# Expert, second attention and gated MLP stages: order of the first products and of the weight splits

**Profile.** One profiled execution on the slowest core, in us unless ns is written; L12 is line 12 of the kernel. 1 busy time (PEld: TensorE's weight loads), 2 busy tenths in 40 slices (PEclk: granted clock), 3 DMA queues, 4 the chain that ended last, 5 costly groups with the idle time before them and its releaser, 6 DMA issues. The chain is left out here.

```text
span 1122.0 us, 17579 instructions; the slowest of 8 cores (1104.5 to 1122.0 us)
## 1 busy us (share of the span) xinstructions
PE 1057.7 (94%) x5453; PEld 891.8 (79%) x5453; DVE 787.5 (70%) x1806; ACT 667.5 (59%) x1538; POOL 653.5 (58%) x511
## 2 busy tenths in 40 slices
PE   3989999999989999999998999999889989999987
PEld 2778888888878888888887888888667768888865
DVE  5258878878887887788688677768865255454557
ACT  4457755755755675676476566656376156556454
POOL 2656845754664685467367547746358256757253
PEclk9999999999999999999999999999999987888879
DMA  8212312242141223223212211311133234545461
GB/s 251 61 29 57 112 49 76 58 113 66 42 120 38 85 59 102 72 52 113 67 57 57 58 38 56 78 30 36 38 109 94 55 101 135 154 124 146 126 184 60
DMA packets 76673, 94.22 MB, mean 84 GB/s; under 512 B 5699, under 2 KB 40387, under 8 KB 76582
## 3 DMA queue, kind: packets, MB, share of 16 engines
q1 hardware_dynamic: 76582, 93.10, 29.5%
HBM read 92.56 MB, written 0.26 MB: 83 GB/s over the span
## 5 line engine op out<-in xcount | busy, mean ns | idle before, releaser
L551 ACT ACTIVATE a_prob<-a_prob,a_neg 128x384 f32<-128x384 f32 (+3 forms) x256 | 141.3, 554 | 173.4 <-DVE a_neg L680 173.4
L481 POOL TENSOR_TENSOR a_rope<-a_rope,a_sin 128x512 f32<-128x512 f32 x72 | 93.0, 1292 | 211.6 <-ACT a_rope L532 211.6
L715 DVE SCALAR_TENSOR_TENSOR all_acc<-a_ps_x,a_inv,all_acc 128x512 f32<-128x512 f32 x236 | 176.3, 747 | 21.6 <-PE a_ps_x L64 3.6
L673 DVE CUSTOM_DVE_ANT_0 a_prob<-wide_ps_wide,a_mask 128x384 f32<-128x384 f32 (+3 forms) x256 | 112.6, 484 | 45.9 <-PE wide_ps_wide L64 45.8
L62 PE MATMUL a_ps_x<-a_wo_lo,a_oT_hi 128*128 128x512 f32 x256 | 112.1, 438 | 13.2 <-DVE a_rope L623 8.9
L697 DVE TENSOR_TENSOR a_pT_lo<-a_ps_t,a_pT_hi 128x384 fp32r<-128x384 f32 (+1 forms) x192 | 108.9, 595 | 11.2 <-ACT a_pT_hi L560 5.6
L484 POOL TENSOR_TENSOR a_rope<-a_rope 128x512 f32<-128x512 f32 x72 | 94.5, 1312 | 13.6 <-DVE a_rope L623 2.9
L64 PE MATMUL a_ps_x<-a_wo_hi,a_oT_hi 128*128 128x512 f32 x256 | 100.6, 393 | 0.0
L63 PE MATMUL a_ps_x<-a_wo_hi,a_oT_lo 128*128 128x512 f32 x256 | 100.4, 392 | 0.0
L469 POOL TENSOR_TENSOR a_wo_lo<-wide_ring,a_wo_hi 128x512 fp32r<-128x512 f32 x65 | 84.9, 1307 | 23.7 <-ACT a_wo_hi L524 23.7
L843 PE MATMUL a_ps_t<-all_ident,a_prob 128*128 128x128 f32 x640 | 91.1, 273 | 3.4 <-DVE a_pT_lo L697 3.4
(11 more groups left out here) (365 smaller groups left out, 3292.0 us busy)
## 6 DMA issues: line engine op xcount, KB each, us to landing
wide_ring<-in_L_attn_w_q SPq DMA_DIRECT2D x64, 256.0 KB, 3.6
wide_ring<-in_L_attn_w_o SPq DMA_DIRECT2D x64, 256.0 KB, 2.8
all_x<-in_L_wmod SPq DMA_DIRECT2D x11, 1024.0 KB, 7.4
wide_ring<-in_L_attn_w_lv SPq DMA_DIRECT2D x32, 256.0 KB, 3.1
wide_ring<-in_L_attn_w_lo SPq DMA_DIRECT2D x32, 256.0 KB, 2.6
wide_ring<-in_L_ffn_w SPq DMA_DIRECT2D x24, 256.0 KB, 3.1
wide_ring<-in_L_attn_w_k SPq DMA_DIRECT2D x16, 256.0 KB, 2.9
wide_ring<-in_L_attn_w_v SPq DMA_DIRECT2D x16, 256.0 KB, 3.4
```

Source lines behind the costliest of these rows:

```text
L481: pool.tensor_tensor(swapped[:, n % 2], swapped[:, n % 2], k["sin"][:], ALU.mult).then_inc(sin_done, 1)
L551: act.activation(row, row, ACT.Exp, bias=neg[:, u % 2, i:i + 1], scale=SCALE, accum_out=total[:, u % 4, i:i + 1]).then_inc(exp_done, 1)
L673: dve.tensor_tensor_reduce(prob[:, u % 2, SCORE_AT[i]:SCORE_AT[i] + (i + 1) * P], ps_s[:, bank, at:at + (i + 1) * P], k["mask"][:, S - (i ...
L715: dve.scalar_tensor_tensor(total_to[:, t, :], bank_of(item), inv[:, u % 4, t:t + 1], total_to[:, t, :], ALU.mult, ALU.add).then_inc(bank_f ...
```

**Old kernel.**

| what | value |
|---|---|
| time before, median of 2 runs | 1112.57 us (1111.69 to 1113.45) |
| profiled execution, its own time | 1124.05 us |
| its span, slowest core (core 0) | 1122.0 us, mean granted clock 0.956 |
| spans of the cores | 1104.5 to 1122.0 us |
| PE / DVE / ACT / POOL busy, share of the span | 94% / 70% / 59% / 58% |
| experts, 818 to about 908 us: PE busy in 818 to 833, in 833 to 850 | 12.12 of 15 us, 15.32 of 17 us |
| second attention, 908 to 1081 us: PE busy in 908 to 920, 920 to 935, 935 to 1080 | 10.38 of 12, 12.37 of 15, 141.79 of 145 us |
| MLP: PE busy in 1081 to 1090, 1090 to 1104, 1104 to 1118 | 6.92 of 9, 13.03 of 14, 11.28 of 14 us |
| MLP: DVE busy in the same three | 6.38, 13.00, 11.84 us |
| granted clock of core 0 in 833 to 850, 908 to 920, 935 to 1080, 1081 to 1090, 1090 to 1104 | 1.00, 0.76, 0.81, 0.69, 0.96 |
| granted clock of core 4 in 935 to 1080 | 0.95 |

**Reference program.**

```python
h = layernorm(x) * (1 + cb) + sb                  # layer 0, before the experts
strength = mean(abs(h)) over text / over vision tokens
router_input = concat([h, ratio], -1); scores = softmax(router_input @ gate_w + gate_b)
pre = einsum('bsd,edf->ebsf', h, w1) + b1         # 3 experts, 512 x 512
act = stack([tanh(pre[0]), gelu(pre[1]), silu(pre[2])])
expert_out = einsum('ebsf,efd->ebsd', act, w2) + b2
x = x + gb * (the two best experts, weighed)

h = layernorm(x) * (1 + ca) + sa                  # layer 1, attention
q, k, v = h @ w_q, h @ w_k, h @ w_v               # 32 heads, 8 key/value groups, head 128
x = x + ga * (softmax(causal(q k^T * scale)) v @ w_o)

h = layernorm(x) * (1 + cb) + sb                  # layer 1, MLP, width 1376
x = x + gb * ((silu(h @ W_gate^T) * (h @ W_up^T)) @ W_down^T)
```

**Patch.** In the expert stage the first three products of the first expert run side by side, chunk by chunk, in the three banks of `ps_out`; `h` is written in place into PSUM (`ps_wide`), so later products wait until its absolute values are taken. The pieces of the third expert's `w1` come between those of the first `w2`, the gating multiply runs two pieces ahead, and the transposes of the weights stand one product later. In the second attention `h` also stays in PSUM; the projections k 0, v 0 and k 1 run side by side, k 1 is no longer computed after the first scores, and the transposes of v 0 come before the scores. In the last group the output products of the group before follow the transposes of the probabilities, in the place of 14 filling matmuls. The four first pieces of the gate matrix are split at the end of the attention's block, and the MLP has more filling matmuls ahead of its first product (14 and 14, before 9 and 4). ScalarE takes the pieces of the probabilities ahead of `wo` in the first and the last group.

```diff
-        norm.h, next_norm.x_n = h, x_n
+        norm.h, next_norm.x_n = ps_wide, x_n
         gate = gates[:, 0, 1]
-        stages = [(0, 0), (1, 0), (0, 1), (2, 0), (1, 1), (2, 1)]
-        pieces = [(e, m, c) for e, m in stages for c in range(NC)]
-        split_by = {stage: (n + 1) * NC for n, stage in enumerate(stages)}
-        SPLITS = [(4, 5), (6, 7), (8,), (9,), (10, 11), (12, 13), (14, 15), (16,), (17,), (18,), (19,), (20,)]
+        FIRST = 3
+
+        def pre_bank(m):
+
+            return ps_out[:, m] if m < FIRST else ps_pre[:, m % 3]
+
+        pieces = ([(e, 0, c) for e in (0, 1) for c in range(NC)] + [(0, 1, 0), (0, 1, 1)] + [(2, 0, c) for c in range(NC)]
+                  + [(0, 1, 2), (0, 1, 3)] + [(e, 1, c) for e in (1, 2) for c in range(NC)])
+        piece_n = {piece: n for n, piece in enumerate(pieces)}
+        gated_order = [n for n, (e, m, c) in enumerate(pieces) if m]
+        SPLITS = [(6, 7), (8,), (9,), (10,), (11, 12), (13,), (14,), (15,), (16,), (17,), (18,), (19,)]
...
-                for stage, (e, m) in enumerate(stages):
-                    of_stage = range(stage * NC, (stage + 1) * NC)
-                    if m:
-                        gated_weights(of_stage[0])
-                    for n in of_stage:
-                        if m and n + 1 < of_stage[-1] + 1:
-                            gated_weights(n + 1)
-                        split_low(n)
+                for n in range(len(pieces)):
+                    if n + 2 in gated_order:
+                        gated_weights(n + 2)
+                    split_low(n)
...
                 for c in range(NC):
-                    act.activation(h_abs[:, c], h[:, c], ACT.Abs, accum_out=abs_sums[:, 0, c:c + 1]).then_inc(abs_done, 1)
+                    act.wait_ge(norm.lo_done[c], 1)
+                    act.activation(h_abs[:, c], norm.h[:, c], ACT.Abs, accum_out=abs_sums[:, 0, c:c + 1]).then_inc(abs_done, 1)
+                split_high(NC)
+                split_high(NC + 1)
                 act.wait_ge(small_in, 16 * 4)
                 for e in range(E):
                     for f in range(FT):
...
                         for n in SPLITS[m]:
-                            if n < 5 * NC:
-                                split_high(n)
+                            split_high(n)
...
                 def pre(e, tiles=range(FT)):
                     for f in tiles:
                         m = e * FT + f
-                        wait(pe, a_lo, m - 2)
+                        if m >= 2 * FIRST:
+                            pe.wait_ge(a_lo, m - 2)
                         for c in range(NC):
                             if f == 0:
-                                pe.wait_ge(split_done, split_by[e, 0] - NC + c + 1)
-                                pe.wait_ge(norm.lo_done[c], 1)
-                            last = mm3(pe, ps_pre[:, m % 3], w1[:, e % 2, c, f * P:(f + 1) * P], hT[:, c, :], c == 0, c == NC - 1)
+                                pe.wait_ge(split_done, piece_n[e, 0, c] + 1)
+                            last = mm3(pe, pre_bank(m), w1[:, e % 2, c, f * P:(f + 1) * P], hT[:, c, :], c == 0, c == NC - 1)
                         last.then_inc(pre_done, 1)
 
+                def pre_first():
+
+                    for c in range(NC):
+                        pe.wait_ge(split_done, c + 1)
+                        pe.wait_ge(norm.lo_done[c], 1)
+                        for f in range(FIRST):
+                            last = mm3(pe, pre_bank(f), w1[:, 0, c, f * P:(f + 1) * P], hT[:, c, :], c == 0, c == NC - 1)
+                            if c == NC - 1:
+                                last.then_inc(pre_done, 1)
+
                 def out(e, tiles=range(TB)):
-                    pe.wait_ge(split_done, split_by[e, 1])
+                    pe.wait_ge(split_done, piece_n[e, 1, NC - 1] + 1)
...
                 keep_busy(pe, ps_out[:, 0], ident, 20)
-                pre(0, range(1))
+                pre_first()
                 pe.wait_ge(gw_lo, 1)
                 for c in range(NC):
                     last = mm3(pe, ps_gate[0:4], gw_split[:, c, :], hT[:, c, :], c == 0, c == NC - 1)
                 last.then_inc(rows_done, 1)
-                pre(0, range(1, 2))
+                pe.wait_ge(abs_done, NC)
+                pre(0, range(FIRST, FT))
                 pe.wait_ge(table_in, 16 * 3)
-                pe.wait_ge(abs_done, NC)
                 pe.wait_ge(part_done, NC)
                 pe.matmul(ps_misc[:, 0:2 * NC], ones[:], abs_sums[:].rearrange("p s c -> p (s c)"), start=True,
                           stop=True).then_inc(sums_done, 1)
                 for t in range(TB):
                     last = pe.transpose(gate_cols[:, t, :], logit_rows[:, t * P:(t + 1) * P], ident[0:4, 0:4])
                 last.then_inc(logits_done, 1)
-                pre(0, range(2, FT))
                 pre(1, range(1))
                 pe.wait_ge(exp_done, 1)
 
                 pe.matmul(ps_misc[:, 64:64 + E], first[:], expd[:, 0], start=True, stop=True).then_inc(one_done, 1)
-                pre(1, range(1, FT - 1))
+                pre(1, range(1, FT))
+                pre(2, range(1))
                 pe.wait_ge(weighed, 1 + E)
                 for t in range(TB):
                     last = pe.transpose(ps_misc[0:4, t * P:(t + 1) * P], weight[:, t, :], ident[:])
                 last.then_inc(turned_w, 1)
-                pre(1, range(FT - 1, FT))
-                pre(2)
+                pre(2, range(1, FT))
                 biases()
                 for e in range(E):
...
-    pieces = [("k", 0, 0)] + [("q", 0, c) for c in range(NC)] + [("v", 0, 0)]
+    pieces = [("k", 0, 0), ("v", 0, 0), ("k", 1, 0)] + [("q", 0, c) for c in range(NC)]
     for g in range(-1, GROUPS):
         if g + 2 < GROUPS:
-            pieces += [("k", g + 2, 0)] + [("q", g + 2, c) for c in range(NC)]
+            pieces += ([("k", g + 2, 0)] if g >= 0 else []) + [("q", g + 2, c) for c in range(NC)]
         if g >= 0:
...
 
-    order = [("k", 0), ("q", 0), ("vT", 0), ("qT", 0), ("v", 0)]
+    first_items = [("k", 0), ("vT", 0), ("k", 1)]
+    order = first_items + [("q", 0), ("v", 0), ("qT", 0)]
     for g in range(1, GROUPS):
-        order += [("q", g), ("k", g), ("qT", g), ("vT", g), ("v", g)]
+        order += [("q", g)] + ([("k", g)] if g >= 2 else []) + [("qT", g), ("vT", g), ("v", g)]
...
         def bank_of(item):
 
                 for piece in pieces:
                     split_low(piece)
+                for c in range(NC):
+                    pool.wait_ge(early_hi, c + 1)
+                    pool.tensor_tensor(hT.lo[:, c], wide_weights["g", 0][:, c], hT.hi[:, c].bitcast(F32),
+                                       ALU.subtract).then_inc(early_lo, 1)
 
...
-                for piece in pieces[NC:RAW]:
+                for piece in pieces[NC:RAW + 1]:
                     split_high(piece)
                 own_columns(hT_own.hi, hT.hi)
                 for c in range(NC):
                     act.wait_ge(norm.lo_done[c], 1)
                 own_columns(hT_own.lo, hT.lo)
                 for g in range(-1, GROUPS):
-                    split_existing(("k", g + 2, 0))
+                    if g < 0:
+                        high(("k", 0))
+                        high(("k", 1))
+                        high(("v", 0))
+                        high(("qT", 0))
+                    else:
+                        split_existing(("k", g + 2, 0))
                     for c in range(NC):
                         split_existing(("q", g + 2, c))
-                    if g + 1 < GROUPS:
+                    if 2 <= g + 1 < GROUPS:
                         high(("k", g + 1))
-                    pT_high(g, 0)
-                    split_existing(("wo", g, 0))
-                    split_existing(("wo", g, 1))
-                    pT_high(g, 1)
-                    split_existing(("wo", g, 2))
-                    pT_high(g, 2)
-                    split_existing(("wo", g, 3))
-                    if g + 1 < GROUPS:
-                        high(("qT", g + 1))
+                    if g in (0, GROUPS - 1):
+                        for pc in range(PARTS):
+                            pT_high(g, pc)
+                        if g == 0:
+                            high(("qT", 1))
+                        for h in range(GH):
+                            split_existing(("wo", g, h))
+                    elif g > 0:
+                        pT_high(g, 0)
+                        split_existing(("wo", g, 0))
+                        split_existing(("wo", g, 1))
+                        pT_high(g, 1)
+                        split_existing(("wo", g, 2))
+                        pT_high(g, 2)
+                        split_existing(("wo", g, 3))
+                        if g + 1 < GROUPS:
+                            high(("qT", g + 1))
                     split_existing(("v", g + 2, 0))
                     if g + 1 < GROUPS:
                         exponentials(g + 1, 0)
```

(115 more changed lines are left out.)

**Forecast.** TensorE was taken to bound the changed stages, with its gaps and the MLP's split pace to win: 11.7 us of gains less 1.5 us for new waits, 1112.6 - 10.2, about 1102 us, 8 times in 10 within 1095 to 1108.

**After the run.** Run time went up by 0.92%.

The changed kernel takes 1124.9 us against 1113.5 us before: the ratio is 1.0092, with a 95% interval of 1.0068 to 1.0117. It is slower by 0.9%, where 1102 us had been forecast. Executions in which a die ran over 1% longer than the other at a lower clock, or which took over 1.5% more than the fastest, are left out of this ratio and stay in the medians.

The account below looks back on a forecast made before the run.

Parts of the forecast that it names:

- The gaps closed and their sum: Experts, second attention, last group and MLP: TensorE's gaps at the seams and slow MLP splits shrink, 11.7 us in all.
- the experts: Expert stage: three products side by side save 3.1 us, the routing-weights wait of 1.7 us goes; together 4.8 us.
- the second attention with its last group: Second attention: mended k 0 saves about 1.7 us, 2 in all; last group: filling matmuls and oT wait, 2.4 us.
- the MLP: MLP: four of 35 pieces split earlier and a shorter wait for h, less longer filling: 2.5 us.
- The new waits: Behind the closed gaps: waits that come up there, 1.5 us taken off the sum.
- the strongest way to the other side: Clock lower from the experts on: some 30 us at 0.8 speed give back 6 us, new waits the rest, 1114 us.
- Filling matmuls ahead of the MLP: Before the MLP's first product: longer filling costs up to 1 us but may lift the clock, which stood at 0.69.

**Why the prediction was wrong.**

The main cause of the slower time is TensorE's granted clock: on pairs of cores it falls from 1.00 (the 2.4 GHz level) to 0.81 of that in the first products that the change put side by side, and those cores then take longer than the change saves. What shows it is core 5 beside core 0 in the profile of the changed kernel. Core 5 kept its clock in the experts and ended at 1100.3 us; core 0 fell at 826.5 us and ended at 1121.8 us. From the start of the experts to the end core 5 needed 277.8 us and core 0 303.2 us: the low clock costs 25.4 us, against 11.6 us that core 5 won over the kernel before. Waits don't make this difference: for the scaled probabilities, the largest new one, core 0 waited 4.0 us and core 5 4.6 us. The time is that of the slowest core, and of the 20 executions of the changed kernel the 14 whose cores all end below 1135 us had at least one low pair each (42 of 56 pairs, a mean clock under 0.97; 29 of 36 in the nine of them whose dies ended level).

That it is the new first products was shown by parts, on one chip. With the new experts alone in the kernel before, the clock of the low cores fell at 826 us, in the expert stage, and the kernel took 1119.7 us; with the experts put back and the rest changed it stayed at 1.00 there and fell at 918 us, in the first products of the second attention, and the kernel took 1120.1 us; with all of it 1125.1 us; with none of it 1112.6 us and no pair low.

Point by point:

- **The gaps closed and their sum** came out as forecast on core 5: the experts won 4.0 us (4.8 forecast), the second attention with its last group 5.2 us (2 and 2.4 forecast), the MLP 2.4 us (2.5 forecast), 11.6 us together (11.7 forecast). Part of that agreement is luck, since the clock is in these numbers too. Core 5 stood at 0.94 from 940 to 970 us before and at 1.00 after; on core 6, which had 1.00 there both times, the second attention won only 2.7 us. The MLP of core 5 fell to 0.81, and where the clock held the MLP won 4.2 to 4.4 us. Over cores 2 to 7 the three stages won 9.7 to 16.5 us.
- **The new waits**, for which 1.5 us were taken off, came. The product left behind the first scores didn't cover the softmax, and TensorE waits 3.1 us for the scaled probabilities, which took VectorE 2.59 us there for a pair of score rows; another wait of 0.9 us came in the last group. Before, VectorE scaled the same pair in 0.75 us, with GpSimd idle; now GpSimd splits weights beside it (1.27 and 2.73 us from 937.7 us on). The forecast had no term of its own for that wait.
- **The step that failed** is the one from this sum to the time: that the clock would go on as before. It was named as the strongest way to the other side, but stood at nothing in the sum, was priced at 6 us for an earlier fall, and was given too little chance: the range ended at 1108 us. Two readings were wrong in it. The profiled execution of the kernel before had its two slowest cores at 0.81 from 921 us on and took 1124 us, beside timed runs of 1112.6 us; that was taken for the usual course, while it was a rare one (in three later sets of its runs 3 of 104 pairs were low). So the low clock was counted as paid already. And the fall was taken to cost only in the 30 us or so by which it came earlier, while it held cores that otherwise stand near 1.00 at 0.81 from 826.5 us to the end of the second attention at 1083 us: 9.2 us in the experts (94.1 against 84.9 us) and 16.3 us in the second attention (170.3 against 154.0 us). That is 25 us where 6 had been priced. In the MLP the two cores took the same time, 38.8 and 38.9 us, as both were at 0.81 for most of it.
- **Filling matmuls ahead of the MLP** did only half of what had been hoped. On core 0 the first product waited 0.3 us for `h` in place of 1.5 us, and the clock from 1081 to 1090 us was 0.94 where it had been 0.69. But from 1092 us on it was 0.81 again, where the kernel before had 1.00, and core 5 fell to 0.81 at 1071.8 us. With the clock lost the MLP took 38.8 and 38.9 us, with the clock kept 36.8 to 37.0 us.
- **The condition that no row of before showed** is the chip, or the time of its runs, which no run tells apart. With two first products side by side in place of three, the changed kernel took 1101.6 us on one chip, all cores at about 0.98, and 1123.6 us on another. The changed kernel itself was slower on both chips on which it was run again, 1124.4 and 1125.1 us, and was not run on the one that holds its clock.

The Trainium skill, page "TensorE: Matmul & The Clock Gate", section "Seeing it yourself", tells of a peak-current limiter that takes a whole die to 13/16 of its clock, 81.2%, once a third core of it starts dense matmuls. The level agrees with the 0.81 in the rows. The extent doesn't: cores 0 and 1 stood at 0.81 while cores 2 and 3 of the same die, with the same stream of matmuls, had 1.00 from 826 to 860 and from 990 to 1040 us, so the measurement here says pairs.

What stays open: whether the fall comes from the closed gaps alone, or from something else in the new openings, such as `h` standing in PSUM. Filling the gaps of the kernel before with idle products gave 1114.2 us and no fall, but on the chip where the new experts brought none either, and it was not tried on another. Nor does the fall need a new opening: in the profiled execution of the kernel before two cores were low from 921 us on, and with the new experts alone two cores fell at 1076 us, in the MLP that was left as before. It is open too why the low cores came back to full clock near 985 us with the new experts alone and not in the changed kernel.

**What to carry to other kernels.**

When a kernel keeps TensorE near full on all cores, count the clock with the gaps: here a change that closed gaps of 12 us lost 25 us of clock on the cores that set the time. Compare the spans and the granted clock core by core, since the cores that kept their clock show what the new order is worth and the slowest what the clock takes, and check that a stage is compared at the same clock on both sides. When the profiled execution stands 1% from the timed runs, don't take its clock for the usual one.

**What the runs showed of the hardware that was not expected.**

- The granted clock of TensorE stood at 0.81, with short drops below it, on cores with full matmul streams, reached within a row of matmuls that had no wait between them, at 826.5, at 918.6 and at 1071.8 us. From 826.5 us it stayed there for 256 us on core 0, came back to 1.00 at the start of the MLP, after TensorE had idled for 2.7 us, and fell again.
- It fell in pairs, cores 0 and 1, 2 and 3 and so on, and two cores of a pair end within a few us of each other when low (1121.8 and 1120.7 us).
- Chips, or the times at which they were used, differ: the same program took 1101.6 us on one and 1123.6 us on another, while the kernel before took 1114.4 and 1113.2 us there.
- Scaling the same two score rows took VectorE 2.59 us at 938 us, beside a busy GpSimd, and 0.75 us before, beside an idle one.
